# A graph-attention edge loop by pairs of tiles: target rows and accumulation per pair, gathered rows added by TensorE for one pair and by VectorE for the other

## The chip, the cores and the metric

One core of a Trainium2 chip runs the whole program. The metric is the device time of one execution in microseconds, and lower is better. The engines named below are TensorE (PE in the profile, with its weight loads as PEld), VectorE (DVE), ScalarE (ACT), GpSimd (POOL) and SyncE (SP, which here only issues DMAs).

## The reference, cut to what matters

Two graph layers run over 12500 nodes with 256 features. The first is a GATv2 layer over 200000 edges sorted by target, with four heads of 64; the second is a small attention layer over 131072 edges that gates four experts.

```
s     = x_l[src] + x_r[dst] + e_attr @ W_e.T           # edges x 4 heads x 64
s     = leaky_relu(s, 0.2)
alpha = einsum('ehc,hc->eh', s, att)
amax  = segment_max(alpha, dst);  ex = exp(alpha - amax[dst])
out   = segment_sum(ex * x_l[src], dst) / (segment_sum(ex, dst) + 1e-16) + bias
```

A node also has an edge to itself, with the mean of its edges' attributes.

## The kernel before

**Tiling.** Targets are cut into 98 blocks of 128 nodes. The edges of a block are laid out in tiles of 128 edges, padded at the block's end, so that every tile has one target block. A group is four tiles (`GROUP = 4`). The count of tiles is the worst case for 98 blocks, whatever the data: 1660 tiles, 415 groups for the first graph (G1), 281 groups for the second (G2). All groups run, in a loop that is unrolled eight times (`UNROLL = 8`).

**Stages.** First come bucketing of edges and node projections, while GpSimd scatters the edge records into DRAM. Then G1's edge loop; a finish per pair of node blocks (self edge, normalization, silu); G2's edge loop; and the experts.

**G1's loop, group t.** Each engine has its own program of the group's steps and they meet at semaphores.

- SyncE loads the group's edge records (L782) and, for each of the four tiles, the 128 rows of `x_r` of its target block (L788, into `trow`, two buffers).
- GpSimd gathers for each tile 128 rows of `x_l` (L801, into `tab`, four slots). A gather for group t starts when the aggregation of group t-4 is done with the slot.
- VectorE makes a one-hot matrix of edge against target (L989). TensorE transposes it (L821) and the records (L823). ScalarE copies these to SBUF (L928, L929, L931).
- TensorE sums per tile target rows, attributes times `W_e` and gathered rows in PSUM (L839, L842, L844: three fp32 products). ScalarE and VectorE make the leaky relu of it (L938, L1002), VectorE multiplies with `att` (L1020) and reduces to 16 scores per edge (L1030), which it splits into two bf16 parts (L1033, L1038).
- TensorE spreads the scores over a 128 x 512 matrix per tile: one product for the penalty (L855) and 32 per group for the scores (L860). VectorE reduces it to the maximum per target (L1053), updates the running maxima (L1083 to L1085) and the differences (L1088). TensorE brings them back to the edges (L871), VectorE subtracts (L994), ScalarE takes the exponent (L943) and weighs the gathered rows with it, 16 instructions per group (L951).
- TensorE aggregates per tile with the one-hot matrix (L880 for the weighted rows, L884 for the attributes). VectorE rescales the block's old sums and adds the new (L1069 four times and L1071 once per tile).

**What sets the order.** The code order of `body` in each engine's loop. On TensorE the body of group t is: masked scores of tiles 0 and 1, transposes of t+2, masked scores of tiles 2 and 3, aggregation of t-1 (two tiles), sums of t+2 (two tiles), aggregation of t-1 (two tiles), sums of t+2 (two tiles), edge maxima of t. The sums of t+2 wait for the gather of t+2.

Of the kernel before, what the change touches and what calls it, by code (L numbers as in the profile page):

```python
# [16 lines left out]
F32 = mybir.dt.float32  # L17
# [16 lines left out]
GROUP = 4  # L34
SLOTS = 4
# [5 lines left out]
class Graph:  # L41
# [4 lines left out]
    def __init__(self, name, edges, chunk, dims, width, words, extra):  # L46
# [6 lines left out]
        tiles = (edges + BLOCKS * (P - 1)) // P  # L53
# [96 lines left out]
def build(nc, x, src1, dst1, attr, w_lr, b_lr, w_e, att, bias, w_gat, att_src, att_dst, b_gat,  # L150
          ln_gamma, ln_beta, w1, b1, w2, b2, src2, dst2, out):
    ctx = ExitStack()
    with ctx:
# [46 lines left out]
        att_sb = sb("att_sb", [P, FEAT])  # L200
        bias_sb = sb("bias_sb", [P, FEAT])
# [60 lines left out]

        tab = wide_part(SLOTS, GROUP * G1.width)
        trow = wide_part(2, GROUP * FEAT)
# [4 lines left out]
        relu = staged_attr[:, :, :].rearrange("p o n -> p (o n)")[:, 0:GROUP * FEAT]  # L269
        score = sb("score", [P, SLOTS, GROUP * HEADS])  # L270
        score_hi = sb("score_hi", [P, 2, GROUP * HEADS], BF16)
# [15 lines left out]
        nxl = wide_part(2, 2, HEADS * (DIMS + 1))  # L287
# [18 lines left out]
        s_weights = sem("weights_loaded")  # L306
        s_dve = sem("vector_step_done")
# [64 lines left out]
        def vector_counts(v, g, n, first):  # L372
# [23 lines left out]
            n.link(nc.vector.tensor_scalar(tiles_i[:, :], banks[0][:, 0:BLOCKS], float(P - 1), None, ALU.add))  # L396
            n.link(nc.vector.tensor_scalar(tiles_i[:, :], tiles_i[:, :], 7, None, ALU.arith_shift_right))
            n.link(nc.vector.tensor_copy(tiles_of[:, :], tiles_i[:, :]))
# [175 lines left out]
        SCATTER2_RUNS = G2.cols // G2.chunk  # L574
# [62 lines left out]
        def scalar_nodes(act):  # L637
# [4 lines left out]
            def body(k, o, rows, more=True, tail=False):  # L642
# [6 lines left out]
                for t in range(2):  # L649
                    wait(act, lr_in_psum, q * 2 + (t + 1))  # L650
                    bank = banks[2 + 2 * o + t]
                    nc.scalar.copy(nxl[:, o, t, :].rearrange("p (h d) -> p h d", h=HEADS)[:, :, 0:DIMS],
                                   bank[:, 0:FEAT].rearrange("p (h d) -> p h d", h=HEADS)).then_inc(lr_ready, 1)
                    nc.scalar.copy(nxr[:, o, t, :], bank[:, FEAT:2 * FEAT]).then_inc(lr_ready, 1)
                wait(act, lr_ready, q * 4 + 4)
# [20 lines left out]
        def wait_nodes_stored(engine):  # L676
            engine.wait_ge(node_stored[0], 48 * (PAIRS // 2 + 1))
            engine.wait_ge(node_stored[1], 48 * (PAIRS // 2))

# [43 lines left out]
        def tensor_nodes(pe):  # L723
            def body(k, o, rows):
# [9 lines left out]
                wait(pe, lr_ready, (q - 1) * 4)  # L734
                for t in range(2):
# [4 lines left out]
                    nc.tensor.matmul(bank[:, :], ones[0:1, :], blr_sb[0:1, :],  # L740
                                     start=False, stop=True).then_inc(lr_in_psum, 1)
            pe.wait_ge(s_weights, WEIGHTS)
# [3 lines left out]
            pe.wait_ge(lr_ready, 4 * PAIRS)  # L746
# [63 lines left out]
        def tensor_edges_loop(pe, g):  # L810
# [16 lines left out]
            def sums(t, half):  # L827
# [3 lines left out]
                if half == 0:  # L831
                    wait(pe, s.ohT, (t.g + 1) * (3 if is1 else 2))
                    wait(pe, s.trow[t.half], t.half_uses * 64 + 64)
                    if is1:
                        wait(pe, s.tab[o], t.uses * 64 + 64)
# [890 lines left out]
```

## Time and profile before

| | us |
|---|---|
| median of 3 runs (lowest, highest) | 13619.56 (13602.78, 13624.29) |
| the profiled execution | 13638.96 |
| its span, first to last instruction | 13637.0 |

Around the span lie 2 us. The profiled execution is 19 us above the median, 0.14%. A row of the timeline gives the start in us from the span's start, the duration, engine, line, operation, operands and count, and in brackets the idle time of that engine before it and what ended it. Rows that start closer together than they last are pipelined: what one costs in a row of equals is the distance between starts. A matmul in fp32 is recorded as two.

### The profile page before, as it was taken

How to read it: one execution, taken by the hardware profiler on the slowest of the kernel's cores; microseconds unless marked ns; L12 is line 12 of the kernel's file. 1: busy time of each engine (PE TensorE's matmuls, PEld its weight loads, DVE VectorE, ACT ScalarE, POOL GpSimd, SP SyncE). 2: the span in 40 equal slices, each digit the busy share in tenths (PEclk: the TensorE clock that was granted, in tenths of full speed). 3: DMA queues.
4: the chain of work that ended last, by engine and by line, in shares of the span. 5: the costliest groups of instructions: out<-in, count | busy, mean ns of one | idle time of the engine just before them, and what ended most of it. 6: DMA issues, size and time to landing. Idle time of an engine off the chain costs nothing. (4 is left out here: it accounts for less than half of the span.)

```text
span 13637.0 us, 247593 instructions
## 1 busy us (share of the span) xinstructions
PE 10071.2 (74%) x63175; PEld 8364.0 (61%) x63175; DVE 9595.1 (70%) x33927; ACT 3810.9 (28%) x12095; POOL 5704.9 (42%) x5781
## 2 busy tenths in 40 slices
PE   0000266089999999999999985359999999979999
PEld 0000022078888888888888874247777777768887
DVE  7788777088888888888888887866666666631111
ACT  0000011044555455554545542111111111112222
POOL 0477777746666666663333320013333333310000
PEclk9999866599999999999999996556666666679999
DMA  1011133123333333333333332230000000100000
GB/s 64 7 12 12 32 79 77 19 79 82 84 85 85 85 81 85 84 84 83 84 82 83 84 78 66 73 35 7 7 6 6 7 7 6 7 24 17 17 17 15
DMA packets 1057632, 662.93 MB, mean 49 GB/s; under 512 B 627178, under 2 KB 997859, under 8 KB 1056416
## 3 DMA queue, kind: packets, MB, share of 16 engines
q1 hardware_dynamic: 787182, 328.27, 9.6%
q0 software_dynamic: 203136, 264.19, 9.4%
q10 hardware_dynamic: 66610, 64.40, 1.5%
q14 instruction: 667, 5.46, 0.1%
q8 instruction: 37, 0.61, 0.0%
HBM read 556.92 MB, written 99.34 MB: 48 GB/s over the span
## 5 line engine op out<-in xcount | busy, mean ns | idle before, releaser
L801 POOL DMA_INDIRECT wide<-xl_table,rec x1660 | 1673.4, 1008 | 2496.1 <-PE bank L884 1963.1
L1053 DVE TENSOR_REDUCE tmax<-bank 128x4 f32<-128x512 f32 x2784 | 1888.7, 690 | 792.2 <-PE bank L860 661.0
L860 PE MATMUL bank<-ident_b,score_lo 128*128 128x128 bf16 x11136 | 1931.0, 252 | 0.0
L860 PE MATMUL bank<-ident_b,score_hi 128*128 128x128 bf16 x11136 | 1925.1, 252 | 0.0
L801 POOL DMA_INDIRECT wide<-gate_table,rec x1124 | 1145.9, 1019 | 1843.5 <-PE bank L880 1480.5
L533 POOL DMA_INDIRECT records<-staged_rec,staged_slot x1563 | 1681.9, 1076 | 504.8 <-issue 463.7
L839 PE MATMUL bank<-wide 128*128 128x256 f32 (+1 forms) x5568 | 1459.0, 353 | 374.2 <-DMA wide<-xl_table,rec 301.9
L951 ACT ACTIVATE wide<-wide,weight 128x65 f32<-128x65 f32 x6640 | 1685.1, 341 | 13.4
L880 PE MATMUL bank<-wide 128*128 128x260 f32 (+1 forms) x5568 | 1527.5, 369 | 136.4 <-DVE wide L1048 73.2
L1069 DVE SCALAR_TENSOR_TENSOR arena<-arena,rescale,bank 128x65 f32 x6640 | 1427.8, 275 | 252.1 <-issue 213.2
L860 PEld LDWEIGHTS bank<-ident_b,score_lo 128*128 128x128 bf16 x11136 | 1290.9, 116 | 469.8 <-issue 247.6
L855 PE MATMUL bank<-pen,ident_b 128*128 128x512 bf16 x2784 | 1264.8, 454 | 43.9 <-DVE tmax L1053 43.9
L860 PEld LDWEIGHTS bank<-ident_b,score_hi 128*128 128x128 bf16 x11136 | 1269.3, 114 | 6.4
L839 PEld LDWEIGHTS bank<-wide 128*128 128x128 f32 x5568 | 924.7, 205 | 479.0 <-issue 289.5
L597 POOL DMA_INDIRECT records<-staged_rec,staged_slot x1024 | 1025.8, 1002 | 334.0 <-issue 305.9
L465 PE MATMUL bank<-arena,ones 128*128 128x98 f32 x4 | 1.5, 469 | 1575.0 <-DVE arena L392 1575.0
L880 PEld LDWEIGHTS bank<-wide 128*128 128x128 f32 x5568 | 919.6, 208 | 277.3 <-DVE wide L1048 149.6
L842 PE MATMUL bank<-we_sb,attrT 76*128 76x256 f32 x3320 | 998.9, 382 | 0.0
L844 PE MATMUL bank<-wide,ident 128*128 128x256 f32 x3320 | 995.8, 381 | 0.0
L465 PEld LDWEIGHTS bank<-arena,ones 128*128 128x128 f32 x4 | 1.0, 310 | 1575.5 <-DVE arena L392 1329.9
L821 PE MATMUL bank<-ident,wide 128*128 128x128 f32 x2784 | 540.6, 329 | 558.8 <-DVE wide L989 421.0
L871 PEld LDWEIGHTS bank<-new_max,wide 128*128 128x128 f32 x5568 | 929.9, 244 | 24.4 <-DVE fall L1088 1.5
(224 smaller groups left out, 18298.6 us busy)
## 6 DMA issues: line engine op xcount, KB each, us to landing
wide<-xr_table SPq DMA_DIRECT2D x1660, 128.0 KB
records<-staged_rec,staged_slot POOLq DMA_INDIRECT x2587
wide<-xl_table,rec POOLq DMA_INDIRECT x1660
wide<-adst_table SPq DMA_DIRECT2D x1124, 2.0 KB
wide<-gate_table,rec POOLq DMA_INDIRECT x1124
records<-wide SPq DMA_DIRECT2D x4, 3942.5 KB, 24.5
rec<-records SPq DMA_DIRECT2D x415, 38.0 KB
xl_table<-wide ACTq DMA_DIRECT2D x49, 260.0 KB, 2.7
```

The costliest lines, as they stand in the source:

```text
L533: nc.gpsimd.indirect_dma_start(out=out_rows, out_offset=bass.IndirectOffsetOnAxis(ap=staged_slot[0:r, o, j:j + 1], axis=0), in_=staged_rec ...
L597: nc.gpsimd.indirect_dma_start(out=out_rows, out_offset=bass.IndirectOffsetOnAxis(ap=staged_slot[:, 0, j:j + 1], axis=0), in_=staged_rec2[ ...
L801: nc.gpsimd.indirect_dma_start(out=tab[:, o, j * g.width:(j + 1) * g.width], out_offset=None, in_=gathered[g], in_offset=bass.IndirectOffs ...
L839: last = nc.tensor.matmul(dst, ohT[:, o, j, :], trow[:, t.half, j * width:(j + 1) * width], start=True, stop=not is1)
L842: nc.tensor.matmul(dst, attrT[:, o, :], we_sb[:, j, :], start=False, stop=False)
L844: last = nc.tensor.matmul(dst, ident[:, :], row, start=False, stop=True)
L855: nc.tensor.matmul(bank[:, :].rearrange("p (h e) -> p h e", h=HEADS), ident_b[:, :], pj.unsqueeze(1).broadcast_to([P, HEADS, P]), start=Tr ...
L860: last = nc.tensor.matmul(bank[:, h * P:(h + 1) * P], half[:, t.half, c:c + 1].broadcast_to([P, P]), ident_b[:, :], start=False, stop=(h = ...
L880: last = nc.tensor.matmul(AGG[j % 2][:, 0:g.sums], oh[:, o, j, :], tab[:, o, j * g.width:j * g.width + g.sums], start=True, stop=True)
L951: last = nc.scalar.activation(row, row, ACT.Copy, scale=weight[:, j * HEADS + h:j * HEADS + h + 1])
L1053: nc.vector.tensor_reduce(tmax[:, j, :], MASKED[j % 2][:, :].rearrange("p (h e) -> p h e", h=HEADS), AX.X, ALU.max).then_inc(s.m_read, 1)
L1069: nc.vector.scalar_tensor_tensor(a[:, c], a[:, c], r, bank[:, c], ALU.mult, ALU.add)
```

## The change

It has four parts in G1's loop, and some that follow from them.

**Pairs.** Blocks are padded to an even count of tiles (`run = 2`), so that tiles 0 and 1 of a group have one target block, and 2 and 3 too. Target rows are loaded once per pair, the aggregation sums a pair in one PSUM bank with the attributes in the same product (128 x 277, the attributes copied behind the gathered rows by ScalarE), and VectorE rescales and adds once per pair. The worst-case count goes from 1660 tiles to 1756, 439 groups.

**Leaky relu.** It is now 0.6 s + 0.4 |s|. The linear part is folded into the projections (`wl_linear`, `we_linear`) and comes as four more columns of a gathered row and one small product per group, so that ScalarE takes |s| and VectorE multiplies and reduces as before. The target's linear part drops out of the softmax and is not computed.

**Scores.** Their two bf16 parts are transposed once per group by TensorE, and 16 products per group with a selection column spread them instead of 32.

**Rows.** `ROWS_ON_PE = (0,)`: TensorE adds the gathered rows for the first pair, VectorE for the second. TensorE sums the second pair before it transposes the scores.

Besides, 64 chunks of 16 columns scatter G2's records: 48 in G1's loop, two scatters behind each group's gathers (before, 32 chunks of 32 columns, four scatters behind each), and 16 in the finish. The finish has two more small VectorE steps per pair of blocks.

```diff
+PAIR = 2
+ROWS_ON_PE = (0,)
-        tiles = (edges + BLOCKS * (P - 1)) // P
+        tiles = (edges + BLOCKS * (run * P - 1)) // (run * P) * run
-G1 = Graph("gnn", 200000, 32, DIMS, HEADS * (DIMS + 1), 2 + EDGE_DIM + 1, EDGE_DIM + 1)
-G2 = Graph("ffn", 131072, 32, EXPERTS, HEADS * (EXPERTS + 1) + HEADS, 2, 0)
+G1 = Graph("gnn", 200000, 32, DIMS, HEADS + HEADS * (DIMS + 1), 2 + EDGE_DIM + 1, EDGE_DIM + 1, 2)
+G2 = Graph("ffn", 131072, 16, EXPERTS, HEADS * (EXPERTS + 1) + HEADS, 2, 0, 1)
...
+                wait(sp, s.s_psum[1], t.g - 1)
+                for p in range(PAIR):
+                    sp.dma_start(trow[:, t.half, p * FEAT:(p + 1) * FEAT],
+                                 xr_table[bass.ds(regs[2 * p] * P, P), :]).then_inc(s.trow[t.half], 16)
...
+                wait(pool, s.agg_psum, (t.g - (SLOTS - 1)) * PAIR)
...
+            def sums(t, p):
+                wait(pe, s.size[p] if p in ROWS_ON_PE else s.added[p], t.g)
+                if p == 0:
+                    wait(pe, s.ohT, (t.g + 1) * 3)
+                    wait(pe, s.trow[t.half], t.half_uses * 32 + 32)
+                if p in ROWS_ON_PE:
+                    wait(pe, s.tab[o], t.uses * 64 + 64)
...
+            def body(t, left):
+                start = isinstance(t.g, int) and t.g == 0
+                penalty(t, 0)
+                penalty(t, 1)
+                wait(pe, s.scoreT, t.g + 1)
+                masked(t, 0)
+                masked(t, 1)
+                if left >= 2:
+                    transposes(t.near(2))
+                for j in (2, 3):
+                    penalty(t, j)
+                    masked(t, j)
+                if left >= 1:
+                    linear(t.near(1))
+                if not start:
+                    aggregate(t.near(-1), 0)
+                if left >= 2:
+                    sums(t.near(2), 0)
+                if not start:
+                    aggregate(t.near(-1), 1)
+                edge_max(t)
+                if left >= 2:
+                    sums(t.near(2), 1)
+                if left >= 1:
+                    score_transpose(t.near(1))
...
+            def turn(t):
+                wait(v, s.scoreT_psum, t.g + 1)
+                nc.vector.tensor_copy(scoreT[:, t.half, :], SCORE_T).then_inc(s.scoreT, 1)
```

TensorE, from the last aggregation of a group's body to the first masked scores of the next. `wide` is the SBUF region that holds `tab`, `trow` and the one-hot matrices, `bank` is PSUM. Before:

```order
L884 MATMUL bank<-rec,wide 128x17
L839 MATMUL bank<-wide 128x256
L842 MATMUL bank<-we_sb,attrT 128x256
L844 MATMUL bank<-wide,ident 128x256
L839 MATMUL bank<-wide 128x256
L842 MATMUL bank<-we_sb,attrT 128x256
L844 MATMUL bank<-wide,ident 128x256
L871 MATMUL bank<-new_max,wide 128x4 x4
L113 ISA
L855 MATMUL bank<-pen,ident_b 128x512
L860 MATMUL bank<-ident_b,score_hi 128x128
L860 MATMUL bank<-ident_b,score_lo 128x128
```

The same stretch now:

```order
L942 MATMUL bank<-wide 128x277
L933 MATMUL bank<-new_max,wide 128x4 x4
L890 MATMUL bank<-wide 128x256
L892 MATMUL bank<-we_sb,attrT 128x256
L890 MATMUL bank<-wide 128x256
L892 MATMUL bank<-we_sb,attrT 128x256
L909 MATMUL bank<-ident_b,score_split 32x128
L116 ISA
L915 MATMUL bank<-pen,ident_b 128x512 x2
L922 MATMUL bank<-scoreT,select 128x128 x8
```

The edge maxima (128x4) moved ahead of the second pair's sums, these have lost their third product, and the transposition of the scores stands last.

VectorE, the end of a group's body and the start of the next (`gate_rows` holds the table of block numbers, from which a register load reads). Before:

```order
L989 TENSOR_TENSOR wide<-iota,rec 128x512
L771 ISA
L771 TENSOR_LOAD gate_rows
L994 TENSOR_TENSOR shifted<-score,bank 128x16
L113 ISA
L1053 TENSOR_REDUCE tmax<-bank 128x4
```

And now:

```order
L1125 TENSOR_TENSOR arena<-arena,bank 128x277
L1054 ISA
L116 REGISTER_ALU
L1057 TENSOR_TENSOR wide<-iota,rec 128x512
L1102 COPY scoreT<-bank 32x128
L824 ISA
L824 TENSOR_LOAD gate_rows
L116 REGISTER_ALU
L1062 TENSOR_TENSOR shifted<-score,bank 128x16
```

The copy of the transposed scores, which waits for TensorE, now stands ahead of the register load and of the subtraction L1062.

## Rows read from the trace of the kernel before

**Rows 1.** Stages: length, busy us (PE, PEld, DVE, ACT, POOL), PEclk, DMA share, GB/s.

```profile
2757.00:8259.00 5502.00, 5060.06 (x36717) 4436.86 (x36716) 4862.82 (x18549) 2754.43 (x9481) 2703.08 (x2768) 0.98 0.31 83
8259.00:9084.00 825.00, 320.75 (x1142) 220.76 (x1140) 622.06 (x1534) 136.25 (x357) 47.41 (x64) 0.51 0.28 65
9084.00:12030.00 2946.00, 2702.70 (x17896) 2295.84 (x17894) 1935.96 (x9247) 423.70 (x1118) 1132.26 (x1110) 0.64 0.10 7
```

**Rows 2.** Timeline of TensorE in G1's loop: start, us, what, count.

```profile
7018.77 0.67 PE L839 MATMUL bank<-wide 128*128 128x256 f32 x2 [0.72 <-DMA wide<-xl_table,rec]
...
7020.58 0.60 PE L842 MATMUL bank<-we_sb,attrT 76*128 76x256 f32 x2
...
7021.45 0.60 PE L880 MATMUL bank<-wide 128*128 128x260 f32 x2
7021.89 0.29 PE L884 MATMUL bank<-rec,wide 128*128 128x17 f32 x2
7022.03 0.69 PE L880 MATMUL bank<-wide 128*128 128x260 f32 x2
7022.55 0.29 PE L884 MATMUL bank<-rec,wide 128*128 128x17 f32 x2
7022.69 0.68 PE L839 MATMUL bank<-wide 128*128 128x256 f32 x2
...
7025.37 0.95 PE L871 MATMUL bank<-new_max,wide 128*128 128x4 f32 x8
7026.18 0.38 PE L855 MATMUL bank<-pen,ident_b 128*128 128x512 bf16 x1
...
7031.61 0.70 PE L839 MATMUL bank<-wide 128*128 128x256 f32 x2 [0.78 <-DMA wide<-xl_table,rec]
```

**Rows 3.** Timeline of GpSimd in the same stretch.

```profile
7023.65 0.95 POOL L801 DMA_INDIRECT wide<-xl_table,rec  x1 [8.05 <-PE bank L884]
...
7027.67 0.95 POOL L801 DMA_INDIRECT wide<-xl_table,rec  x1 [0.30 <-issue]
```

**Rows 4.** Timeline of SyncE's queue in the same stretch.

```profile
7025.71 1.91 SPq L788 DMA_DIRECT2D wide<-xr_table  x4
```

**Rows 5.** Stretches of the same group, columns as in rows 1.

```profile
7024.60:7025.25 0.65, 0.65 (x5) 0.57 (x4) 0.57 (x4) 0.39 (x1) 0.34 (x2) 1.00 0.00 0
7025.25:7026.25 1.00, 1.00 (x11) 0.97 (x10) 1.00 (x6) 0.80 (x2) 0.69 (x2) 1.00 0.57 133
...
7029.25:7031.00 1.75, 1.58 (x14) 1.36 (x11) 1.75 (x6) 1.75 (x8) 0.00 (x0) 1.00 0.77 269
7031.00:7031.61 0.61, 0.00 (x1) 0.01 (x1) 0.61 (x7) 0.61 (x4) 0.00 (x0) 1.00 0.00 0
```

**Rows 6.** VectorE's costliest groups by line and form, 3000 to 8000 us.

```profile
L1053 DVE TENSOR_REDUCE tmax<-bank 128x4 f32<-128x512 f32 x1508 | 1017.8, 691 | 169.2 <-PE bank L860 165.3
L1002 DVE SCALAR_TENSOR_TENSOR staged_attr<-bank,staged_attr 128x512 f32<-128x512 f32 x754 | 513.0, 680 | 0.0
L1030 DVE TENSOR_REDUCE score<-staged_attr 128x16 f32<-128x1024 f32 x377 | 456.6, 1211 | 0.0
L1071 DVE TENSOR_TENSOR arena<-arena,bank 128x17 f32 x1510 | 247.5, 164 | 0.0
```

**Rows 7.** ScalarE's groups by line and form, 3000 to 8000 us.

```profile
L951 ACT ACTIVATE wide<-wide,weight 128x65 f32<-128x65 f32 x6035 | 1531.9, 341 | 12.2
L938 ACT ACTIVATE staged_attr<-bank 128x512 f32<-128x512 f32 x754 | 445.6, 597 | 491.6 <-DVE score_hi L1033 454.0
```

**Rows 8.** Timeline of VectorE where the loop goes back to its start.

```profile
6040.59 0.69 DVE L989 TENSOR_TENSOR wide<-iota,rec 128x512 f32<-128x512 f32 x1
6044.95 0.17 DVE L994 TENSOR_TENSOR shifted<-score,bank 128x16 f32<-128x16 f32 x1 [3.68 <-issue]
```

**Rows 9.** Stretches ahead of and at that place, columns as in rows 1.

```profile
6041.50:6045.00 3.50, 0.90 (x14) 0.61 (x11) 0.05 (x1) 0.00 (x0) 2.59 (x4) 1.00 0.79 222
6045.00:6048.50 3.50, 3.23 (x20) 2.62 (x21) 2.58 (x5) 3.31 (x13) 2.89 (x3) 0.52 0.16 49
```

**Rows 10.** A small VectorE step of the finish, by line, 8300 to 9050 us.

```profile
L1313 DVE TENSOR_TENSOR small<-max,small 128x8 f32<-128x8 f32 x49 | 8.2, 167 | 7.4 <-DVE small L1312 4.0
```

**Rows 11.** Waits in the finish, 8300 to 9050 us: us, times, longest.

```profile
POOL rstd L1272 <- DVE variance L1344: 720.1, 49, 59.8
```

More of the change, by code:

```diff
@@ new lines, in pool_gnn_loop, with gather @@
+        def pool_gnn_loop(pool):
+            g, s = G1, sig[G1]
+            def gather(t):
+                o = t.slot
+                pool.wait_ge(s.rec[t.rec], t.rec_uses * 16 + 16)
+                wait(pool, s.agg_psum, (t.g - (SLOTS - 1)) * PAIR)
+                settle(pool, s_settled)
+                for j in range(GROUP):
+                    nc.gpsimd.indirect_dma_start(
+                        out=tab[:, o, j * g.row:j * g.row + g.width], out_offset=None, in_=xl_table,
+                        in_offset=bass.IndirectOffsetOnAxis(ap=rec[:, t.rec, j * g.words:j * g.words + 1], axis=0)
+                    ).then_inc(s.tab[o], 16)
+            run_all(pool, g.groups, gather, lambda k, o: pool_scatter2(pool, k, o), SCATTER2_RUNS)
@@ L890, in body @@
                 masked(t, (0, 1))
-                if is1:
-                    if left >= 2:
-                        transposes(t.near(2))
-                    masked(t, (2, 3))
-                else:
-                    if not start:
-                        edge_max(t.near(-1))
-                    masked(t, (2, 3))
-                    if left >= 2:
-                        transposes(t.near(2))
+                if not start:
+                    edge_max(t.near(-1))
+                masked(t, (2, 3))
+                if left >= 2:
+                    transposes(t.near(2))
                 if not start:
@@ L1013, in lrelu @@
-                last.then_inc(s.s_used, 1)
+                wait(v, s.s_psum, t.g * 2 + (q + 1))
+                if q == 0:
+                    wait(v, s.tab[t.slot], t.uses * 64 + 64)
+                rows = tab[:, t.slot, 0:GROUP * g.width].rearrange("p (j w) -> p j w", w=g.width)
+                nc.vector.tensor_tensor(
+                    score[:, t.slot, q * 8:(q + 1) * 8].rearrange("p (j h) -> p j h", h=HEADS),
+                    SUM[q][:, :].rearrange("p (j f) -> p j f", f=FEAT)[:, :, 0:HEADS],
+                    rows[:, 2 * q:2 * q + 2, g.sums:g.sums + HEADS], ALU.add).then_inc(s.s_used, 1)
@@ L1133, in body @@
                     before_regs, regs = list(r8)[:GROUP], list(r8)[GROUP:]
-                if is1 and not start:
-                    shift(t.near(-1))
                 tile_max(t, (0, 1))
-                if not is1 and not start:
+                if not start:
                     shift(t.near(-1))
```

538 lines of the change are left out of this document (389 added, 149 removed).

## The prediction, made before the changed kernel ran

> **What bounds the kernel now.** I read the stages first [rows 1]. G1's loop is 5502 us of the span, 415 groups, 13.26 us each. TensorE is busy 92% of it and VectorE 88%, so neither busy share names the bound. The timeline of one group does. TensorE idles once in a group, 0.72 and 0.78 us, and both times the gather of `x_l` ends the wait, at the first product of the sums [rows 2]. I call that start S. The next S is 12.84 us later (7018.77 to 7031.61), and between them lies a closed chain:
>
> - S to the end of issue of the aggregation behind it: 7018.77 to 7022.69, 3.92 us [rows 2].
> - From there to the first gather, which wants the slot that this aggregation frees: 0.96 us, to 7023.65 [rows 3].
> - Four gathers from GpSimd, first start to last end: 7023.65 to 7028.62, 4.97 us [rows 3].
> - Landing of the last gather, until TensorE starts: 2.99 us, to 7031.61 [rows 2, 3].
>
> Sum 12.84. The chain decides, and TensorE has only 0.8 us of slack behind it. Every eight groups the unrolled loop goes back to its start, and VectorE stands still for 3.68 us with nothing to wait for that the profile shows [rows 8]. Eight groups at 12.84 are 102.7 us and the loop takes 8 x 13.26 = 106.1, so 3.4 us of this come through. The TensorE clock is 0.52 of full, its lower level of 1.2 GHz, in the 3.5 us after such a pause, and full again thereafter [rows 9].
>
> **The chain after the change.** The slots and their condition stay, so the chain stays closed in the same way: sums of t+2, aggregation of t-1, gather of t+3.
>
> *TensorE's piece.* The first pair keeps all three products of each tile: 2.68 us (7018.77 to 7021.45). Behind it stands one pair's aggregation. A 260-column product costs 0.44 us, its 17-column companion 0.14, and the second tile 0.52 and 0.14 [rows 2]. At 277 columns I take 0.44 x 277/260 = 0.47 and 0.52, without the companions. So 3.67 us instead of 3.92.
>
> *GpSimd's piece.* Same code and four gathers of rows 1.5% longer: 0.96 and 4.97 us. In the first 48 turns two scatters follow instead of four; 4.97 plus two at most as long as a gather (1.3 us) is 7.6 us, so they stay hidden.
>
> *The landing.* This is the term that decides. SyncE issues its four loads of target rows 2.06 us after the first gather [rows 4], and the DMA engines are still at 269 GB/s from 7029.25 to 7031.00, when the last gather is due [rows 5]. The first gather has the engines alone: it ends at 7024.60, traffic runs from 7025.25 to 7026.25, 1.65 us after its end. The last traffic ends 0.61 us ahead of TensorE's start [rows 5]. An undisturbed landing is then 1.65 + 0.61 = 2.26 us. Now two loads of 128 KB come instead of four. They still start about 2 us after the first gather, since 0.81 for the edge maxima and 4 x 0.43 for the second pair's sums (7022.69 to 7025.37 is six of such products) replace 2.68. The two that go are the late ones, which meet the last gather. I take 2.3 us, near the undisturbed row; the bounds are 2.2 and today's 2.99.
>
> The Trainium skill puts the fixed cost of one DMA, mostly the receipt of its write, at about 2 us whatever else is in flight (DMA: Bandwidth & Descriptors, section on the anatomy of one DMA). By that figure as an estimate, with about 0.5 us of transfer on top, the landing would be 2.5 us and the change would bring next to nothing. The isolated gather above agrees with a fixed part of that kind.
>
> The chain is 3.67 + 0.96 + 4.97 + 2.3 = 11.90 us per group.
>
> **What else a group costs.** *TensorE* drops 16 of 32 score products, two row products and four attribute products. Its own path from S to the next group's masked scores is 2.68 + 0.99 + 0.81 + 1.73 and about 0.4 for the transposition and its copy, 6.6 us; from there to the next S it needs some 4.3 (two penalties and score products, transposes, two tiles with a maximum between, one pair's aggregation). That is 10.9, so it waits 1.0 us for the gather. *ScalarE* has 16 weighings and four passes of 512 (0.34 and 0.60 at most [rows 7]) and stays under 8 us. *VectorE*: four tile maxima at 0.69, four instructions of 512 columns at 0.68 (rows, two weighings, one-hot), a reduction at 1.21, four passes over the sums of 260 to 277 columns that I put between 17 columns (0.164) and 512 (0.680) at 0.42, and 14 small ones at 0.165 [rows 6] make 10.7. Successive ones overlap by about 0.07, which gives back 1.4. To that comes what is serial: the trip by TensorE from the copy of the transposed scores to the first maximum and the register load behind that copy (0.9), four dependent steps of the scores, and a wait of some 0.7 for ScalarE's second |s|, which comes behind all weighings. I get 11.3 us, within 0.5. VectorE is hence next in line, 0.6 behind the chain.
>
> *The pause* stays: 3.68 us on VectorE every eight groups. The slack in front of S takes a part, the low clock behind it costs some again; I take 3.0 us per eight groups, 0.375 per group, bounds 1.4 and 3.9.
>
> *More groups.* 439 instead of 415. So G1's loop takes 439 x (11.90 + 0.375) = 5389 us, 113 less than 5502. At the old 13.26 it would take 5821.
>
> *Clock.* The wait of 1.0 us is longer than today's 0.75, and with 30% fewer products around it. TensorE's clock was full through such waits, and low only after the pause or in stages of small products: 0.64 in G2's loop though it is busy 92% of it [rows 1]. I allow 0.05 us per group, 22 us.
>
> *Finish.* Two more dependent small VectorE steps at 0.167 + 0.035 (1.7 us over 49) for 49 pairs of blocks are 20 us [rows 10]. The scatters moved there stand in GpSimd's queue behind its power step; it waits 14.7 us for each next one [rows 11], and six scatters last under 8 us: nothing, and 1 us per pair if that cover went. Bucketing, projections (hidden behind GpSimd's scatter), G2's loop and experts I put at nothing.
>
> **Sum.** -113 + 22 + 20 = -71 us on the profiled 13638.96: 13,568. The median lies 19 lower, so **13,550 us**.
>
> **Rivals.** Break-even is where G1's loop takes 5502 - 42 = 5460 us, 12.44 per group, or 12.06 without the pause: a landing of 2.46 us.
>
> *The landing does not shrink.* Mechanism: the two remaining loads and the record load (38 KB) still meet the last gathers, or a gather's own row fetches set the time. At 2.99 the chain is 12.59 and the loop 439 x 12.97 = 5692: **13,850 us**, slower. For it: traffic from 7025.25 to 7026.25 is only 133 GB/s, so a gather isn't fast alone either. Against it: 2.26 for the undisturbed gather.
>
> *The chain opens up more.* If the third gather, which is slowed together with the loads, becomes faster too and the landing is 2.2, VectorE's 11.3 (or even 11.0) sets the pace with the pause nearly in full, 11.7 per group: **13,280 us**.
>
> *The clock drops.* If a longer wait in front of S lets TensorE's clock fall to 1.2 GHz in a fifth of the groups, its 3.67 us in the chain take twice as long there, 0.73 on average, 322 us: **13,870 us**. Decides from about one group in twenty. Against it: full clock through waits of 0.78 us [rows 2, 5]. The Trainium skill states it as a rule that throttling is the default and sustained activity lifts it, and that waits for DMA inside a loop bring it back (TensorE: Matmul & The Clock Gate, section on HAM oscillation); by that rule this rival grows with every product that the change removes. Of that, the trace shows only the drop after the pause.
>
> *No effect of the pairs on the bound* (the same 13.26 per group): 13,940 us. Against it: the piece of TensorE shrinks with certainty.
>
> **Chances.** Forecast (13,450 to 13,680) 0.45, of which 0.32 is faster, 0.10 level and 0.03 slower. VectorE at the pace 0.21. Landing unchanged 0.18. Clock 0.12, of which 0.02 level. No effect 0.04. A measurement of this kernel tells 0.2%, 27 us, from no change. That gives faster 0.53, same 0.12, slower 0.35. The range of 8 in 10 reaches from 13,260 to 13,880.
>
> **What will show it.** Right: the profile of the changed kernel has TensorE waiting about 1 us for the gather in front of the first pair's sums, S to S about 11.9 us, last gather's end to S about 2.3 us, gathers' first start to last end still 4.9 to 5.0, granted clock 0.95 or more in G1's loop, and a loop of about 5400 us. Wrong: a landing of 2.9; no wait for the gather and VectorE busy without gaps (then its own list above is the bound); a clock of 0.8; or a finish longer by over 40 us.

## The result and the profile after

| | before | after |
|---|---|---|
| median of 3 runs, us | 13619.56 | 13767.64 |
| lowest, highest | 13602.78, 13624.29 | 13750.28, 13775.48 |
| span of the profiled execution | 13637.0 | 13773.8 |

The ratio is 1.0109, 95% interval 1.0086 to 1.0132: 1.1% slower, where 0.5% faster was forecast. From G1's first gather to its last the program takes 5639.6 us instead of 5540.4, which is 99 of the 137 us between the two spans. The finish takes 10 more (20 were forecast), G2's loop 20 (nothing was forecast), the rest is 7. The prediction's 5502 us for the loop before were a window of stages that starts 45 us behind the first gather. From gather to gather its forecast of 91 us less stands against 99 more.

The page of the changed kernel first, with what answers to [rows 1] and with two stretches inside G1's loop (length, busy us of PE, PEld, DVE, ACT, POOL, then PEclk, DMA share, GB/s):

```profile
2718.00:8390.00 5672.00, 5085.58 (x28082) 3725.80 (x28083) 4221.75 (x11849) 2869.96 (x10520) 2557.81 (x2668) 0.94 0.25 66
9183.00:12135.00 2952.00, 2684.15 (x17850) 2279.49 (x17848) 1920.99 (x9188) 424.41 (x1118) 1190.05 (x1124) 0.64 0.09 7
7100.00:7200.00 100.00, 91.38 (x517) 66.93 (x514) 76.64 (x218) 52.65 (x195) 49.00 (x52) 0.95 0.25 68
8150.00:8250.00 100.00, 79.82 (x372) 57.77 (x371) 56.58 (x160) 39.29 (x144) 22.98 (x24) 0.80 0.34 51
```

The clock of G1's loop is 0.94 instead of 0.98, and near the loop's end it is 0.80 while the DMA engines carry fewer bytes in more time. Neither is visible in the usual group. Here is TensorE in one, which answers to [rows 2]:

```profile
7024.42 0.67 PE L890 MATMUL bank<-wide 128*128 128x256 f32 x2 [0.60 <-ACT attrT L992]
...
7027.09 1.10 PE L942 MATMUL bank<-wide 128*128 128x277 f32 x4
7028.03 0.95 PE L933 MATMUL bank<-new_max,wide 128*128 128x4 f32 x8
...
7036.08 0.67 PE L890 MATMUL bank<-wide 128*128 128x256 f32 x2 [0.38 <-DMA wide<-xl_table,rec]
...
7048.12 0.67 PE L890 MATMUL bank<-wide 128*128 128x256 f32 x2 [1.11 <-DMA wide<-xl_table,rec]
```

Two things end the wait in front of the sums, the gather and ScalarE's copy of the transposed records, `attrT` (waits from 3000 to 8000 us: total, times, longest):

```profile
PE bank L890 <- DMA wide<-xl_table,rec: 174.4, 216, 2.7
PE bank L890 <- ACT attrT L992: 81.2, 131, 0.7
```

And GpSimd and SyncE's queue, which answer to [rows 3, 4]:

```profile
7029.05 0.98 POOL L860 DMA_INDIRECT wide<-xl_table,rec  x1 [3.99 <-PE bank L942]
...
7032.95 0.95 POOL L860 DMA_INDIRECT wide<-xl_table,rec  x1 [0.30 <-issue]
```

```profile
7030.99 0.87 SPq L847 DMA_DIRECT2D wide<-xr_table  x2
```

So the chain is 3.61 + 1.02 + 4.85 + 2.18 = 11.66 us, where 3.67 + 0.96 + 4.97 + 2.3 = 11.90 was forecast. The 2.18 us are the landing, from the last gather's end to TensorE's start. Over all 196 groups from 3000 to 7600 us in which the gather ends the wait, its median is 2.2 us, and 2.9 in the kernel before. The usual group is even better than the prediction has it. The loss lies in two kinds of groups that are not usual.

**The turn of the loop**, every eight groups, answers to [rows 8, 9]. VectorE, then TensorE:

```profile
7078.59 0.21 DVE L1102 COPY scoreT<-bank 32x128 bf16<-32x128 bf16 x1 [1.12 <-PE bank L909]
7083.42 0.17 DVE L1062 TENSOR_TENSOR shifted<-score,bank 128x16 f32<-128x16 f32 x1 [4.62 <-issue]
```

```profile
7083.74 1.09 PE L875 MATMUL bank<-ident,wide 128*128 128x128 f32 x4 [4.10 <-DVE shifted L1062]
...
7087.45 2.19 PE L942 MATMUL bank<-wide 128*128 128x277 f32 x4
7089.44 1.06 PE L890 MATMUL bank<-wide 128*128 128x256 f32 x2
...
7093.87 1.09 PE L942 MATMUL bank<-wide 128*128 128x277 f32 x4
```

```profile
7083.50:7093.50 10.00, 9.76 (x32) 7.05 (x33) 7.88 (x23) 6.64 (x24) 0.49 (x1) 0.52 0.00 0
```

TensorE stands for 4.10 us, and then its clock is at 0.52, the level of 1.2 GHz, for 10 us, through the very stretch from the sums to the aggregation that the chain consists of (L942 lasts 2.19 us there and 1.09 again behind it). By the trace's record of the granted clock, 24 of the loop's 52 such turns are followed by 6.8 us at this level and 28 by 10.2. Before the change the loop had 44 such stretches of 3.4 us and 5 of 6.8. The two groups around a turn take 15.5 and 14.2 us (medians, from one subtraction L1062 to the next), and eight groups without empty tiles take 99.2 us instead of 8 x 11.62 = 93.0: 6.2 us per turn.

**The last 23 groups** consist of filler records alone: the 200000 edges of these data need 1664 tiles, 416 groups of the 439 (before, 1613 tiles, so that about 12 of 415 groups were empty). Each takes some 16.9 us. TensorE and GpSimd in one of them:

```profile
8206.24 1.18 PE L942 MATMUL bank<-wide 128*128 128x277 f32 x4
8210.37 1.19 PE L890 MATMUL bank<-wide 128*128 128x256 f32 x2 [2.95 <-DMA wide<-xl_table,rec]
```

```profile
8204.98 0.95 POOL L860 DMA_INDIRECT wide<-xl_table,rec  x1 [0.30 <-issue]
8217.79 1.09 POOL L860 DMA_INDIRECT wide<-xl_table,rec  x1 [11.86 <-PE bank L942]
```

The last gather ends at 8205.93 and lands 4.44 us later, instead of 2.18, though no scatter is there and the loads are the usual ones; TensorE waits 2.95 us and runs at half speed behind it (1.19 against 0.67). All filler records point to one row of zeros. In the kernel before, two first gathers in a row of its last groups are 16.4 us apart, too, instead of 12.8:

```profile
8085.21 0.95 POOL L801 DMA_INDIRECT wide<-xl_table,rec  x1 [11.41 <-PE bank L884]
...
8101.65 0.95 POOL L801 DMA_INDIRECT wide<-xl_table,rec  x1 [11.47 <-PE bank L884]
```

### The profile page after: what moved, and what is told of

Its sections match the earlier page's. It is cut to its first block and busy times, and to the rows that moved or that the text cites. A ratio compares the mean times of both kernels' runs of the same rounds, so it can differ in the third digit from the quotient of the medians.

```text
span 13773.8 us, 214253 instructions
## 1 busy us (share of the span) xinstructions
PE 10156.5 (74%) x55120; PEld 7756.1 (56%) x55120; DVE 8922.7 (65%) x27212; ACT 3918.8 (28%) x13135; POOL 5888.7 (43%) x5973
## 5 line engine op out<-in xcount | busy, mean ns | idle before, releaser
L1017 ACT ACTIVATE wide<-wide,weight 128x65 f32<-128x65 f32 x7024 | 1783.9, 342 | 14.2
L890 PE MATMUL bank<-wide 128*128 128x256 f32 x3512 | 1181.6, 419 | 332.8 <-DMA wide<-xl_table,rec 245.3
L892 PE MATMUL bank<-we_sb,attrT 76*128 76x256 f32 x3512 | 1103.3, 396 | 0.0
L942 PE MATMUL bank<-wide 128*128 128x277 f32 x3512 | 1065.1, 428 | 2.4 <-ACT wide L1017 2.4
L1274 PE MATMUL bank<-ident_b,score_lo 128*128 128x128 bf16 x4496 | 984.4, 295 | 0.0
L1274 PE MATMUL bank<-ident_b,score_hi 128*128 128x128 bf16 x4496 | 978.1, 294 | 0.0
L890 PEld LDWEIGHTS bank<-wide 128*128 128x128 f32 x3512 | 640.7, 201 | 563.7 <-ACT attrT L992 212.3
L1926 DVE SCALAR_TENSOR_TENSOR staged_rec<-bank,gate_t,staged_rec 128x256 f32<-128x256 f32 x392 | 171.7, 480 | 1032.5 <-PE bank L1886 1032.5
L1274 PEld LDWEIGHTS bank<-ident_b,score_lo 128*128 128x128 bf16 x4496 | 626.1, 139 | 259.9 <-issue 223.2
L892 PEld LDWEIGHTS bank<-we_sb,attrT 76*128 76x128 f32 x3512 | 709.0, 202 | 111.0
L942 PEld LDWEIGHTS bank<-wide 128*128 128x128 f32 x3512 | 670.6, 202 | 120.8 <-issue 3.4
L1876 PE MATMUL bank<-arena,wide 128*128 (+1 forms) x3136 | 722.5, 382 | 0.0
L1886 PE MATMUL bank<-wide 128*128 128x256 f32 x3136 | 700.7, 379 | 0.0
```

The lines of the kernel that those rows point to most:

```text
L890: nc.tensor.matmul(dst, ohT[:, o, j, :], trow[:, t.half, p * FEAT:(p + 1) * FEAT], start=True, stop=False)
L892: last = nc.tensor.matmul(dst, attrT[:, o, :], we_sb[:, j, :], start=False, stop=p not in ROWS_ON_PE)
L942: last = nc.tensor.matmul(AGG[p][:, 0:g.acc], oh[:, o, j, :], tab[:, o, j * g.row + HEADS:(j + 1) * g.row], start=(j % 2 == 0), stop=(j % ...
L1017: last = nc.scalar.activation(row, row, ACT.Copy, scale=weight[:, j * HEADS + h:j * HEADS + h + 1])
L1274: last = nc.tensor.matmul(bank[:, h * P:(h + 1) * P], half[:, t.half, c:c + 1].broadcast_to([P, P]), ident_b[:, :], start=False, stop=(h = ...
L1876: last = nc.tensor.matmul(banks[c][:, 0:2 * P].rearrange("p (t n) -> p t n", t=2), w1_sb[:, e, r, c * P:(c + 1) * P], z[:, :, r * P:(r + 1 ...
```

## The experiments

Medians are in us, and a ratio is to the kernel before, which was timed again beside each set of experiments: 13621.72 (E1 to E4), 13622.12 (E5 to E8), 13600.99 (E9 to E12) and 13634.64 (E13 to E15). These differ by up to 34 us, so a difference of that size between two sets shows nothing by itself.

### E1 and E2: filler records that point to rows of their own

```diff
-                n.link(nc.gpsimd.memset(f[:, :, 0:1], ZERO_ROW))
+                n.link(nc.gpsimd.iota(f[:, :, 0:1], [[1, g.tiles // 4]], base=0, channel_multiplier=90))
```

> The changed kernel with one edit: the records that fill unused places no longer all point to one and the same row of zeros, but each to a row of its own (what is gathered for them is multiplied by an empty one-hot row either way). The last 23 of 439 groups consist of nothing but such records; in the profile of the changed kernel each takes 16.9 us, with the last gather landing 4.4 us after its end, where the groups before take 11.6. Theory 'one row': 128 fetches of one row land late, whatever the loop does; then these 23 groups fall to about 11.7 us, 23 x 5.2 = 120 us, and G2's last groups may gain a little: 13,640 to 13,660 us. Theory 'the end of the loop' (the groups are slow because of the clock alone or of what stands around them): no change, 13,768 us. Theory 'more groups are simply too many': 13,768 as well.

> The kernel before with the same edit. It has 12 groups of nothing but filler at its end, of 15 to 17 us each, against 13.3. Theory 'one row': 12 x 3 = 35 us and a little in partly filled tiles: 13,570 to 13,590 us. Otherwise 13,620.

E1: 13573.41, ratio 0.9958 (0.9941 to 0.9975). E2: 13561.18, ratio 0.9956 (0.9939 to 0.9974). One filler group in E1's trace, GpSimd first, then TensorE:

```profile
8043.46 0.95 POOL L860 DMA_INDIRECT wide<-xl_table,rec  x1 [0.30 <-issue]
```

```profile
8046.65 0.69 PE L890 MATMUL bank<-wide 128*128 128x256 f32 x2 [0.73 <-DMA wide<-xl_table,rec]
```

The landing is 2.24 us again and the filler groups take 11.6. 'One row' holds: 128 fetches of one and the same row of `xl_table` land 2.2 us later than 128 fetches of different rows. (Whether any one row would do the same or only this row of zeros was not tried.) The gain of 194 us is more than the 120 expected of the last 23 groups, since 51 of the other tiles are empty too (counted from the edges' targets; the pairing creates them at the ends of blocks): nearly all groups of 14 to 16 us between the usual ones are gone as well. The kernel before gains only 61, of which 52 lie in its G1 loop.

### E3: products in the stand

```diff
                 masked(t, 0)
                 masked(t, 1)
+                if t.o == 0 and not isinstance(t.k, int):
+                    wait(pe, s.ohT, t.near(2).g * 3)
+                    for i in range(36):
+                        nc.tensor.matmul(OHT[:, 0:240], ident_b[:, :], pen[:, t.slot, 0:240],
+                                         start=True, stop=True)
                 if left >= 2:
                     transposes(t.near(2))
```

> The changed kernel with 36 products of 240 columns added on TensorE once in eight groups, where it stands for 4.1 us because VectorE goes back to the start of its loop. They go to a bank that is overwritten afterwards; nothing is left out. Theory 'clock': the two groups at the turn take 15.3 and 13.9 us instead of 11.7 because the granted clock is 0.50 for 10 us behind that stand; with products in it the clock stays full and the turn costs the bare pause less the slack, 2 to 3.5 us instead of 6.4 to 7: 53 x 3 to 4 = 100 to 200 us off, 13,570 to 13,670. Theory 'pause alone' (the stand itself costs all of it and the clock is a sign, not a cause): 13,768, or more by what the products last beyond the stand.

13628.41, 139 us below the changed kernel. The group of the turn keeps its 15.5 us, the next one falls from 14.2 to 11.8. 'Clock' holds for the second, 'pause alone' for the first.

### E4 to E7: who adds which rows, and where TensorE waits

E4 is `ROWS_ON_PE = ()`, E5 `(1,)`, E7 `(0, 1)`. E6 keeps `(0,)` and moves one call:

```diff
                 if not start:
                     aggregate(t.near(-1), 0)
+                    aggregate(t.near(-1), 1)
                 if left >= 2:
                     sums(t.near(2), 0)
-                if not start:
-                    aggregate(t.near(-1), 1)
                 edge_max(t)
```

> The changed kernel with the gathered rows of both pairs added by VectorE (ROWS_ON_PE = ()). The sums of TensorE then no longer wait for the gather. Theory 'chain by GpSimd': TensorE's 0.87 us of row products leave the chain but VectorE gets 0.68 us more; VectorE, at 11.0 to 11.3 us a group, becomes the bound with 11.8 to 12.0: 0 to 60 us slower than the changed kernel, 13,770 to 13,830. If VectorE has that much slack: 13,700. Theory 'the split itself costs' (TensorE and VectorE wait for each other because each has one pair): clearly faster than the changed kernel, under 13,650.

> The changed kernel with the pairs swapped: TensorE adds the gathered rows of the second pair, VectorE those of the first (ROWS_ON_PE = (1,)). Every engine has the same amount of work as in the changed kernel. What differs is where TensorE waits for the gather: behind both aggregations and the edge maxima, where in the changed kernel that wait stands ahead of the second aggregation. Theory 'closed chain' (what costs is that the aggregation which frees the slot for the next gather is queued behind a wait for the gather before it): groups fall from 11.7 to about 11 us and the filler groups at the end from 16.9 to the same 11, as when VectorE adds all rows: 13,300 to 13,420 us. Theory 'work' (the run with all rows by VectorE was fast because TensorE had less to do): 13,720 to 13,790.

> The changed kernel with one call moved: both aggregations of group t-1 stand ahead of the first pair's sums of t+2. The split of the rows stays. Theory 'closed chain': as above, 13,300 to 13,450 us, groups of 11 to 11.3 us. Theory 'the aggregation is late anyway' (the second aggregation waits for ScalarE's last weighings, which stand behind its copies, so moving it up only makes TensorE wait for ScalarE): 13,700 to 13,900.

> The changed kernel with the rows of both pairs added by TensorE (ROWS_ON_PE = (0, 1)). TensorE gets two more products in a row of 0.43 us each, behind the aggregations, VectorE loses 0.68 us. Theory 'closed chain': from the wait to the aggregation nothing changes, so the chain stays near 11.7 us and the end of the loop at 16.9: 13,740 to 13,850 us. Theory 'VectorE is the bound' (TensorE's wait for the gather is only slack): 439 x 0.6 less, 13,500. Theory 'TensorE is the bound': 439 x 0.87 more, 14,150.

The usual group is taken from one first gather to the next.

| | median | usual group | its waits |
|---|---|---|---|
| changed kernel | 13768 | 11.6 | the gather, 0.4 to 1.1, or `attrT`, 0.6 |
| E4 rows by VectorE | 13329 | 10.8, one in eight 12.3 | the transposed scores or a tile maximum, up to 0.6 |
| E5 second pair by TensorE | 13678 | 11.5, one or two in eight 13.0 | a tile maximum, 0.5 |
| E6 aggregations first | 14394 | 13.1 to 15.1 | ScalarE's weighing, 1.65 |
| E7 all rows by TensorE | 13966 | 12.4 | `attrT` or the gather, 0.5 to 0.9 |

E4 was not foreseen in its size: 438 us below the changed kernel, 0.9785 (0.9769 to 0.9802). E5, E6 and E7 say in part why. In E5 no wait for the gather is left and the filler groups run at 11.5 us though they still read one row, so the chain is open, and yet the usual group gains only 0.1 us. TensorE's own path is 10.9 us (the group of 12.04 above less its wait of 1.11), just as the prediction had it, and close below the chain. E5 leaves that path and adds 0.5 for a tile maximum, which VectorE reads only after its addition: 11.5. Between the turns, its 76 groups of 13.0 us are exactly those with a stretch of 3.4 us at the low clock. E4 also takes 0.87 us of row products off the path, which leaves 10.06; the other 0.7 of its 10.8 are a remainder, in which the waits of the table lie. Its filler groups run at 10.8 too. 'Closed chain' as the whole story falls with E5, 'work' falls with E5 as well, since its last 23 groups were cured. Both together fit all four runs, but no run takes the row products away and leaves the chain closed. Nor are the 438 us the worth of this alone: with both repairs below in either kernel, E8 against E10, G1's loop is 246 us shorter (5072.4 against 5318.2), since in E4 the filler groups are cured without the first one. E6 went to its second theory:

```profile
DVE scoreT L1101 <- PE bank L909: 805.9, 316, 4.4
PEld bank L942 <- ACT wide L1016: 738.5, 586, 2.1
PE bank L942 <- ACT wide L1016: 479.2, 450, 1.7
```

(waits of E6 from 3000 to 7500 us: total, times, longest.) Sums between the two aggregations are cover for ScalarE's last eight weighings. In E7 the chain was expected to hide the 0.87 us; it didn't, because TensorE's own path then is 11.8 (10.9 + 0.87), above the chain, and its waits for ScalarE's copies and the gather stay.

### E8: all rows by VectorE, filler rows apart, products in the stand

> Three edits together on the changed kernel: all gathered rows added by VectorE, the filler records pointing to rows of their own, and 36 products of 240 columns on TensorE in the stand once in eight groups. With all rows by VectorE alone it was 13,329 us, its end of the loop no slower than the rest, but the two groups at the turn still at 14.9 and 13.1 to 14.5 instead of 10.8. Theory 'each repairs what the others don't': the filler edit gives little in G1's loop (0 to 40 us, for the groups of 12.1 us among the 10.8), the products 53 x 2 = 100 us: 13,190 to 13,300. Theory 'VectorE paces it and TensorE's clock no longer matters': 13,310 to 13,330.

13171.2, ratio 0.9677 (0.966 to 0.9694), 158 us below E4 and 19 below the range expected. In the changed kernel the two edits bring 333; E4 had already cured the filler groups. Between the turns 46 groups of 12.3 us are left among those of 10.8, exactly those with 3.4 us at the low clock.

### E9: four loads of target rows

```diff
                     sp.dma_start(trow[:, t.half, p * FEAT:(p + 1) * FEAT],
                                  xr_table[bass.ds(regs[2 * p] * P, P), :]).then_inc(s.trow[t.half], 16)
+                    sp.dma_start(trow_more[:, t.half, p * 172:(p + 1) * 172],
+                                 xr_table[bass.ds(regs[2 * p + 1] * P, P), 0:172]).then_inc(s.trow[t.half], 16)
...
-                    wait(pe, s.trow[t.half], t.half_uses * 32 + 32)
+                    wait(pe, s.trow[t.half], t.half_uses * 64 + 64)
```

> The changed kernel with four loads of target rows per group again, as in the kernel before: behind each of its two loads stands one of 172 of the 256 columns, to a place that nobody reads. It tests the term of the prediction on which the chain rested, that the landing of the last gather shrinks from 2.99 us to 2.3 because two loads go. In the changed kernel TensorE waits for the gather in half of the groups, 0.4 to 1.1 us, and a group takes 11.66. Theory 'the loads slow the gather' (two more cost 0.4 to 0.7 us of landing): groups of 12.1 to 12.4, 416 x 0.4 to 0.7: 13,930 to 14,050 us. Theory 'a gather's landing is its own' : 13,768 to 13,790.

14009.17, 242 us above the changed kernel, ratio 1.0304 (1.0278 to 1.033). Waits from 3000 to 8000 us, E9 first, the changed kernel second:

```profile
PE bank L893 <- DMA wide<-xl_table,rec: 381.9, 331, 2.9
```

```profile
PE bank L890 <- DMA wide<-xl_table,rec: 174.4, 216, 2.7
```

One group of E9, GpSimd and then TensorE:

```profile
7056.44 0.95 POOL L863 DMA_INDIRECT wide<-xl_table,rec  x1 [0.30 <-issue]
```

```profile
7059.89 0.70 PE L893 MATMUL bank<-wide 128*128 128x256 f32 x2 [0.97 <-DMA wide<-xl_table,rec]
```

The landing is 7059.89 - 7057.39 = 2.50 us, in the group ahead 2.62, against 2.18; the medians are 2.65 (306 groups) and 2.2. Groups take 12.1 us. 'The loads slow the gather' holds. The time grew as expected of the upper part, but not by the landing alone: between the turns 73 groups, against 18 in the changed kernel, have a stretch at the low clock and take 13.6 to 16.1 us.

### E10 and E11: both repairs in both kernels

E10 is the changed kernel with the edits of E1 and E3, E11 the kernel before with them.

> The changed kernel with both edits that removed something alone: filler records that point to rows of their own (13,573 us alone) and 36 products of 240 columns on TensorE in the stand once in eight groups (13,628 alone). Theory 'two separate costs': the gains add, 13,768 - 194 - 139 = 13,435 us, within 25. Theory 'one cause' (both act through TensorE's clock): clearly less than the sum, 13,500 to 13,560.

> The kernel before with the same two edits. Alone, the filler edit gave it 60 us. Its clock was 0.52 for only 3.5 us behind the stand, against 10 us in the changed kernel, so the products have less to give back: 51 turns x 0 to 1.5 us: 13,490 to 13,570 us. With this the pair change is compared under equal conditions: theory 'the change is sound and was only taxed by the turn of the loop and by the filler' has it 60 to 130 us ahead of this run; theory 'the change brings nothing' has both level.

E10: 13440.55, five us from the sum of the two gains (in G1's loop 5318 us, where the two gains there, 192 and 149, make 5298). E11: 13519.08. They ran on one chip in turn; their ratios to the kernel before are 0.9886 (0.9869 to 0.9902) and 0.9948 (0.9931 to 0.9964), which don't overlap. Under equal conditions the change brings 78.5 us. G1's loop, first to last gather, is 5318.2 against 5438.7 us. The products alone take 50 us off the loop before (5488.8 in E2 to 5438.7 in E11, 1.0 per turn) and 2.6 us per turn off the changed one. At E10's turn, VectorE, and then the 10 us behind it and the whole loop (columns as above):

```profile
7110.52 0.17 DVE L1067 TENSOR_TENSOR shifted<-score,bank 128x16 f32<-128x16 f32 x1 [4.05 <-issue]
```

```profile
7110.50:7120.50 10.00, 9.30 (x57) 7.38 (x56) 8.98 (x26) 6.53 (x24) 2.00 (x3) 1.00 0.01 2
2712.00:8030.00 5318.00, 4992.15 (x29873) 3706.73 (x29873) 4201.34 (x11784) 2849.06 (x10462) 2552.92 (x2667) 1.00 0.25 70
```

VectorE still stands for 4.05 us; the clock behind it is full, and 1.00 over the whole loop. A turn costs 3.7 us instead of 6.2.

### E12, E14: on from E8

E12 puts the first two maxima ahead of VectorE's addition, E14 also ScalarE's copies ahead of the absolute value.

```diff
+                tile_max(t, (0, 1))
                 if left >= 1:
                     add_rows(u, 0)
-                tile_max(t, range(GROUP))
+                tile_max(t, (2, 3))
```

```diff
-                if left >= 1:
-                    size(t.near(1), 0)
                 if left >= 2:
                     copies(t.near(2))
+                if left >= 1:
+                    size(t.near(1), 0)
```

> The run with all rows by VectorE, filler rows apart and products in the stand (13,171 us) with one call moved on VectorE: the maxima of the first two tiles ahead of the addition of the first pair's rows. In its profile TensorE waits 0.47 to 0.51 us in each group for a tile maximum, because VectorE adds 512 columns (0.68 us) before it. Theory 'TensorE paces the group': 10.8 us becomes 10.3, 439 x 0.4 to 0.5 less: 12,960 to 13,000 us. Theory 'VectorE's round trip paces it' (what is late moves to ScalarE's absolute value of the first pair and to the score transpose): 13,150 to 13,250.

> The run with the maxima ahead (13,098 us) with one call moved on ScalarE: the three copies of the transposed one-hots stand ahead of the first pair's absolute value. In its profile TensorE waits 0.40 us on average in each group for the last of these copies. Theory 'ScalarE's order': that wait goes, 416 x 0.4: 12,930 to 12,980 us. Theory 'it is needed in both places' (VectorE then waits for the absolute value instead, 1.4 us later than now): 13,090 to 13,300.

E12: 13097.58, ratio 0.9637 (0.9621 to 0.9654); 74 us less than E8, under half of what 'TensorE paces the group' wanted. The usual group did not get shorter at all (10.8 in both). What went are 40 of the 46 groups of 12.3 us with the low clock, 40 x 1.5 = 60 us. The wait for a maximum went too, and this one stands in its place (E12, waits from 3000 to 7500 us):

```profile
PE bank L890 <- ACT attrT L997: 158.1, 391, 0.7
```

E14: 13081.9, ratio 0.9588 (0.9569 to 0.9608), where 12,930 to 12,980 was expected of the first theory and 13,090 or more of the second. That row is down to 3.7 us. ScalarE weighs the rows later instead, which E12's waits do not show, and two rows grew, which in E12 were 279.7 and 148.7 (E14, 3000 to 7500 us):

```profile
PEld bank L922 <- DVE scoreT L1107: 318.1, 398, 1.1
PEld bank L909 <- DVE score_split L1101: 209.1, 397, 0.6
PEld bank L942 <- ACT wide L1022: 195.2, 396, 0.6
```

The group stays at 10.8 us. Which of the three sets it, or whether VectorE's own list does (its only wait in a usual group of E14 is 0.2 to 0.3 us, for TensorE's products), is not shown. By its G1 loop E14 is 9 us shorter than E12 (4978 against 4987), by the ratios 0.5%; the two were timed in different sets.

### E13, E15: sixteen groups per turn

`UNROLL = 16` in the changed kernel (E13) and in E14 (E15), with eight record buffers as before and two chunks of scattered records per turn.

> The changed kernel with both edge loops unrolled sixteen times instead of eight (the eight record buffers stay, and the chunks of scattered records come two per turn). Theory 'the turn costs': the stand of VectorE and the low clock behind it come 26 times instead of 53 in G1's loop and 17 instead of 34 in G2's: 27 x 6.4 = 173 us less in G1, and 17 x 4 = 68 in G2 (an estimate from groups of 14.2 among 10.5): 13,500 to 13,600 us. Theory 'every eight groups for another reason' (the records' buffers, a scatter chunk): 13,740 to 13,790. Theory 'longer code is dearer to walk through': 13,800 or more.

> The run before this one with the loops unrolled sixteen times. With products in the stand a turn costs 4.1 us in G1's loop (14.9 and 10.9 against twice 10.8) and about 4 in G2's. Theory 'the turn costs': 27 x 4.1 + 17 x 4 = 180 us below the run before this one. Otherwise level with it.

E13: 13697.25, ratio 1.0036 (1.0023 to 1.0049), 70 us below the changed kernel instead of 170 to 270; G1's loop 54 less, G2's 23. E15: 13087.27, ratio 0.9598 (0.9582 to 0.9614), no gain over E14. The first group of a turn in E15 on VectorE, then on TensorE:

```profile
5676.04 0.17 DVE L1069 TENSOR_TENSOR shifted<-score,bank 128x16 f32<-128x16 f32 x1 [6.34 <-issue]
```

```profile
5672.69 0.79 PE L917 MATMUL bank<-pen,ident_b 128*128 128x512 bf16 x2 [3.80 <-issue]
...
5674.37 4.83 PE L959 MATMUL bank<-pen,ident_b 128*128 128x240 bf16 x36
```

VectorE's stand comes half as often, and lasts 6.3 us instead of 4.0 (medians of E15 and E14). TensorE now has a stand of its own at the turn, which waits for nothing that the profile shows and lies ahead of the 36 products, so that they don't fill it. The clock falls behind it (0.62 from 5672 to 5676 us). The group at a turn costs 9.1 us more than a usual one, against 4.0 in E14. G1's loop is 40 us longer than E14's, G2's 27 shorter. In E13 VectorE's stand keeps 4.2 us, but TensorE waits more for gathers: 262 us in 252 groups from 3000 to 7500 us, against 149 in 193 in the changed kernel. So the stand belongs to the turn of the loop, and how long it is isn't fixed. What VectorE and TensorE do in it stays open.

E12, E14 and E15 are the fastest; they lie within 16 us of each other, and the best is 4% below the kernel before.

## Why the prediction was wrong

Faster was forecast, slower was measured. That 13,768 lies inside the range of 8 in 10 is luck: the range reaches so far for a landing that does not shrink and a low clock in usual groups, and neither is what happened. By its own steps, for G1's loop (forecast 5389 + 22 = 5411 us, measured 5640):

| step | forecast | measured | effect on the loop |
|---|---|---|---|
| chain per group | 11.90 | 11.62 in the usual group | 439 x -0.28 = -123 |
| pause per eight groups | 3.0, at most 3.9; 165 in all | 6.2, 53 times; 329 in all | +164 |
| filler groups | as all others | 16.9 instead of 11.6, and empty tiles between | +192 (the same stretch in E1) |
| clock, allowed apart | 22 | contained in the two rows above | -22 |

The sum is +211 of the 229 us between 5411 and 5640; 18 are not assigned. 38 of the 229 come from where the loop was taken to begin (5502 by the window, 5540 from gather to gather), so 191 are the change's. Of the filler's 192 us the kernel before had 52 in its own loop (E2), so 140 are new.

**What failed first: "439 x (11.90 + 0.375)".** It prices 24 more groups at the usual group's cost. In the loop of 439 the last 23 groups are empty and 51 tiles ahead of them, and empty groups were slow already in the kernel before, in the last twelve of its loop. My rows of single groups were all from its middle. E1 shows the mechanism, at 192 us in the loop.

**What failed second: the pause, "3.0, bounds 1.4 and 3.9".** I took the stand's length from [rows 8] and the low clock from [rows 9] as they were. Of the 6.2 us, 3.7 are the stand less the slack (E10) and 2.6 the low clock (E3), which lasts 6.8 or 10.2 us now. The stand itself grew as well: VectorE's has a median of 4.35 us in G1's loop, 3.67 before. Why either grew isn't shown. The rival "the clock drops" had the right mechanism at the wrong place: not behind the wait of 0.4 to 1.1 us in the usual group, but behind the stand and behind the 2.95 us at the end. Its estimate, 13,870, was nearer than the forecast by luck, since it was worked out for the other place. In kernels close to this one the drop does come in usual groups, in E5 behind waits of at most 0.5 us. The Trainium skill's rule that waits for DMA inside a loop bring the throttle back (TensorE: Matmul & The Clock Gate, section on HAM oscillation) agrees with the filler groups, 2.95 us of waiting and then 1.19 for a product of 0.67; the changed kernel's usual groups, with waits of up to 1.11 us, stayed at the full clock.

**What held.** The landing, on which most of the prediction hung: 2.2 against 2.3, and E9 brings 2.5 to 2.6 back with four loads. The prediction's side estimate from a fixed cost of about 2 us whatever else is in flight (the Trainium skill, DMA: Bandwidth & Descriptors, section on the anatomy of one DMA) was 2.5; this case's 2.2, 2.65 and 2.9 us show that the loads in flight do count. The chain as what bounds a group held, though in 131 groups the copy `attrT` ends TensorE's wait and not the gather; TensorE's own path of 10.9 is just below, and its wait was 0.4 to 1.1, forecast 1.0. That VectorE would be next in line at 11.3 did not hold: E4 gives it 0.68 us more and its groups take 10.8. The finish cost 10 of 20. The net gain under equal conditions, 78.5 us (E10, E11), is near the forecast sum of -71 partly by luck: G1's loop gained 120 us where 91 were forecast, and the rest of the program lost 56 (by the two profiled executions) where 20 were. G2's loop was put at nothing and lost 20; its instructions are the same. Its waits on VectorE, 9300 to 11000 us, before and after:

```profile
DVE tmax L1053 <- issue: 69.1, 46, 3.5
```

```profile
DVE tmax L1411 <- issue: 86.7, 35, 4.4
```

Its turns' stands grew from 3.5 to 4.4 us at most, and the 32 in the loop from 103 to 133 us in sum. In E4, E7 and E12 the longest stand is 3.3 to 3.4 us and the loop takes 2905 to 2911 us, with no line of G2's loop changed. Why the stand depends on the rest of the program wasn't tried.

## What to carry to other kernels

Before a group's cost is multiplied by a new count, look at the groups that the new count adds: here they were empty, and empty ones cost 45% more than full ones because all their indices were the same. Let filler indices point to different rows. Where an engine stands at a loop's turn, price the turn as a place of its own, with the clock behind it, and look whether useful or idle products can fill it. And if one engine waits for a transfer ahead of the work that frees the buffer for the next transfer, put that wait, with the work behind it, on another engine (E4); to move the wait behind that work on the same engine brought only 89 us (E5). Idle products belong exactly where the stand is: when the stand moves, as in E15, they no longer fill it.

## What was not expected of the hardware

- 128 fetches of one row land 4.4 us after the gather's end, 128 fetches of different rows 2.2 us (E1).
- A stand of 4.1 us on TensorE was followed by 10 us at 1.2 GHz (6.8 or 10.2 us over the loop's turns), in the kernel before one of the same kind mostly by 3.4 us; 36 products in it kept 2.4 GHz (E10). In E5 the clock fell to 0.53 with TensorE busy 11.51 of 12 us ahead of it and its longest wait there 0.48 us:

```profile
7024.00:7036.00 12.00, 11.51 (x70) 8.39 (x70) 10.15 (x29) 7.00 (x27) 6.01 (x8) 1.00 0.30 77
7036.00:7039.60 3.60, 3.60 (x10) 2.83 (x11) 3.10 (x14) 3.60 (x14) 0.84 (x1) 0.53 0.02 2
```

- VectorE's stand at the turn of G1's loop had medians of 3.6 (E11) to 4.5 us (E9) with eight groups in it, and 4.2 (E13) and 6.3 us (E15) with sixteen. In G2's loop, whose code no run with eight groups changed, it was 3.1 us in some programs and 4.1 in others.
